# Score banks as one tensor, the maxima put first on VectorE, and results by halves, in a fused patch-embedding, attention and expert kernel

**Profiler page.** How to read it: one execution, slowest core, us unless ns; L and a number is a source line. 1 busy time by engine, 2 the same in 40 slices (tenths; PEclk the granted TensorE clock), 3 DMA queues, 4 the chain that set the end, 5 groups by cost and what they waited for, 6 DMA issues and landing times.

```text
span 429.5 us, 9225 instructions
## 1 busy us (share of the span) xinstructions
PE 399.2 (93%) x3677; PEld 345.2 (80%) x3677; DVE 245.7 (57%) x550; ACT 186.4 (43%) x327; POOL 153.9 (36%) x220
## 2 busy tenths in 40 slices
PE   2997989999899988989999999999999999999993
PEld 2786767777777866879988889999999999999982
DVE  4688766767858776624785236664453443435342
ACT  5334427556667555527733256232322322323230
POOL 3272224343543341377434223242333324233230
PEclk9999989999999999999999999999999999999999
DMA  7731000001201222132102012002031111121101
GB/s 201 208 111 75 13 3 22 3 16 67 75 19 61 76 76 37 33 95 67 74 22 46 23 23 81 30 22 49 22 67 43 37 30 22 45 66 46 22 0 43
DMA packets 12438, 22.21 MB, mean 52 GB/s; under 512 B 1939, under 2 KB 10559, under 8 KB 12268
## 3 DMA queue, kind: packets, MB, share of 16 engines
q1 hardware_dynamic: 12396, 21.63, 18.7%
HBM read 19.09 MB, written 1.93 MB: 49 GB/s over the span
## 4 chain that ended last, share of the span: by engine, by line
PE 69%; DVE 15%; POOL 5%; issue 4%; ACT 4%; DMA 2%; POOLq 0%; DVEq 0%; SPq 0%; ACTq 0%
PE ring L89 10%; PE ring L90 10%; PE ring L91 10%; PE proj_a L89 4%; PE proj_a L91 4%; PE proj_a L90 4%; DVE mx L1062 3%; PE ring L1525 3%; PE trans L89 3%; PE trans L90 3%; PE trans L91 3%; PE psY L1538 2%; POOL hf L654 2%; PE ring L1494 2%; DVE stats L934 2%
## 5 line engine op out<-in xcount | busy, mean ns | idle before, releaser
L654 POOL TENSOR_TENSOR hf<-sg,wu 128x456 f32<-128x456 f32 x64 | 74.7, 1173 | 146.3 <-DVE wu L1266 103.3
L89 PE MATMUL ring<-x2h,expert_w_hi 128*128 128x456 f32 x252 | 93.1, 369 | 0.2 <-DVE wu L1266 0.2
L90 PE MATMUL ring<-x2h,expert_w_lo 128*128 128x456 f32 x252 | 92.9, 369 | 0.0
L91 PE MATMUL ring<-x2l,expert_w_hi 128*128 128x456 f32 x252 | 92.3, 366 | 0.0
L1266 DVE TENSOR_TENSOR wu<-ring,wb 128x456 f32<-128x456 f32 x63 | 39.4, 632 | 78.7 <-PE ring L91 69.6
L877 ACT ACTIVATE sg<-ring 128x456 f32<-128x456 f32 x63 | 34.4, 550 | 101.5 <-PE ring L91 101.5
L1273 DVE TENSOR_TENSOR hl<-hf,hh 128x456 fp32r<-128x456 f32 x64 | 52.9, 835 | 30.3 <-ACT hh L884 27.2
L884 ACT CAST hh<-hf 128x456 fp32r<-128x456 f32 x64 | 36.2, 571 | 40.6 <-POOL hf L654 40.6
L89 PEld LDWEIGHTS ring<-x2h,expert_w_hi 128*128 128x128 f32 x252 | 47.3, 188 | 5.4 <-issue 0.7
L91 PEld LDWEIGHTS ring<-x2l,expert_w_hi 128*128 128x128 f32 x252 | 47.3, 188 | 4.8
L90 PEld LDWEIGHTS ring<-x2h,expert_w_lo 128*128 128x128 f32 x252 | 47.3, 188 | 4.4
(11 more groups left out here) (253 smaller groups left out, 724.9 us busy)
## 6 DMA issues: line engine op xcount, KB each, us to landing
wb<-routing_rows SPq DMA_DIRECT2D x32, 228.0 KB, 3.2
stage<-in_expert_weights SPq DMA_DIRECT2D x8, 768.0 KB, 4.2
praw<-in_patches SPq DMA_DIRECT2D x5, 324.0 KB
out_tokens<-res SPq DMA_DIRECT2D x4, 384.0 KB
h<-in_txt SPq DMA_DIRECT2D x2, 616.0 KB
raw<-in_attn_weights SPq DMA_DIRECT2D x1, 1024.0 KB, 15.4
wproj<-in_W_proj SPq DMA_DIRECT2D x1, 768.0 KB, 7.7
h<-emb SPq DMA_DIRECT2D x16, 36.0 KB
```

The source lines that it names most:

```text
L89: pe.matmul(out, whi, xhi, start=first, stop=False)
L90: pe.matmul(out, wlo, xhi, start=False, stop=False)
L91: return pe.matmul(out, whi, xlo, start=False, stop=last)
L654: pool.tensor_tensor(hf[m][:, :], sg[m][:, :], wu[m][:, :], ALU.mult).then_inc(hf_ready, 1)
```

**Timings so far.**

- median of 3 runs: 433.28 us (432.66 to 434.33)
- the profiled execution's own time: 431.2 us
- its span, first to last instruction or transfer: 429.5 us
- TensorE busy: 399.2 us, 93%
- TensorE busy from 173 to 422 us: 245.8 of 249.0 us
- VectorE busy: 245.7 us, 57%
- ScalarE busy: 186.4 us, 43%
- GpSimd busy: 153.9 us, 36%
- TensorE share of the chain that ended last: 69%
- granted TensorE clock, mean: 0.994

**Reference program.**

```python
c_kv = x @ W_dkv.T
q_lat = jnp.einsum('bqhd,hdl->bhql', q, k_eff)
attn = jnp.einsum('bhql,bkl->bhqk', q_lat, c_kv) / sqrt(hs)
attn = jnp.where(causal[None, None], attn, -jnp.inf)
attn = jax.nn.softmax(attn, axis=-1)
y_lat = jnp.einsum('bhqk,bkl->bhql', attn, c_kv)
y = jnp.einsum('bhql,hld->bqhd', y_lat, v_eff).reshape(B, T, C)
...
h = jax.nn.silu(gate) * up
e_out = jnp.einsum('beti,eid->betd', h, Wd)
out = jnp.einsum('bte,betd->btd', weights, e_out)
```

**Change tried.** It has four parts.

1. The two tensors of PSUM `ring0` and `ring1` become one of four banks. One instruction takes the maxima of an image (it was two, each of two banks) and one takes its exponentials (it was two). TensorE waits for the one instruction where it waited for each half.
2. On VectorE `maximum(n + 1)` is the first thing in each turn of the loop. `third_moments(n - 2)` moves from the top of turn n to its middle (even n) or its end (odd n, 4 and 6). The token moments are split into `token_stats` and `token_aggregates` and placed around the maxima; the moments of the last embedding tile go to the end of turn 2. `embeddings_normalised(4)` on ScalarE and `embeddings(4)` on GpSimd move from turn 1 to turn 2, `x2_norm(1)` from the top of turn 8 to turn 7.
3. `embed(5)` on TensorE is split 4 and 2 instead of 3 and 3.
4. The results go by halves of the columns, k = 0 and 1: a new semaphore `first_half_done` after m = 0 of the last `down` lets ScalarE copy that half while m = 1 runs, each half is transposed, added and written by itself. The two DMAs of a chunk are now 114 rows by 4 images by 128 columns each.

```diff
-        ring = [psum(f"ring{i}", 1024) for i in range(2)]
+        whole = psum("ring", 2048)
+        ring = [whole[:, i * 1024:(i + 1) * 1024] for i in range(2)]
...
-        def pair(a):
-            return ring[a][0:T, :].rearrange("p (b x) -> p b x", b=2)[:, :, 0:TC]
+        def banks():
+            return whole[0:T, :].rearrange("p (b x) -> p b x", b=NB)[:, :, 0:TC]
...
             def chunk_out(c):
-                sp.wait_ge(res_ready, 2 * c + 2)
-                for a, b in ((0, 96), (96, T)):
-                    sp.dma_start(out.rearrange("(c i) t n -> t c i n", i=4)[a:b, c:c + 1, :, :],
-                                 res[a:b, :, :].unsqueeze(1)).then_inc(out_sent, 16)
+                for k in range(2):
+                    cols = slice(k * 128, (k + 1) * 128)
+                    sp.wait_ge(res_ready, 2 * c + k + 1)
+                    sp.dma_start(out.rearrange("(c i) t n -> t c i n", i=4)[:, c, :, cols],
+                                 res[:, :, cols]).then_inc(out_sent, 16)
...
             def exponentials(n):
                 act.wait_ge(st_ps, n + 1)
                 after(act, pv_ps, n)
-                for a in range(2):
-                    act.activation(probs[:, 2 * a:2 * a + 2, :], pair(a), ACT.Exp).then_inc(exp_done, 1)
+                act.activation(probs[:, :, :], banks(), ACT.Exp).then_inc(exp_done, 1)
...
                 if n > 0 and e == 0:
-                    act.wait_ge(down_done, n)
-                    after(act, o_ps, c - 1)
+                    act.wait_ge(first_half_done, c)
+                    after(act, o_ps, 2 * (c - 1))
                     act.copy(oT[:, 0, :], trans[:, 0:TC]).then_inc(oT_ready0, 1)
...
             def maximum(n):
                 after(dve, m_ps, n)
                 dve.wait_ge(s_ps, n + 1)
-                for a in range(2):
-                    dve.tensor_reduce(mx[:, :].rearrange("p (i x) -> p i x", x=STRIP)[:, 2 * a:2 * a + 2, 0:NB],
-                                      pair(a).rearrange("p b (j k) -> p b j k", j=NB), AX.X, ALU.max).then_inc(max_done, 1)
+                dve.tensor_reduce(by_strip(mx[:, :])[:, :, 0:NB], banks().rearrange("p b (j k) -> p b j k", j=NB),
+                                  AX.X, ALU.max).then_inc(max_done, 1)
...
             embedded(5)
-            embedding_moments(5)
-            tokens_in(2)
-            dve.wait_ge(text_in[1], 16)
-            token_moments(6, 9)
-            seeds(5)
...
             for n in range(1, NI):
-                if n >= 2:
-                    third_moments(n - 2)
-                if n == 8:
-                    x2_norm(1)
                 if n + 1 < NI:
                     maximum(n + 1)
...
                     if n == 3:
-                        tokens_in(3)
-                        token_moments(9, 12)
-                        seeds(6)
+                        token_stats(10, 12, 1)
...
+                    if n == 4:
+                        tokens_in(4)
+                        step.join()
+                        token_stats(12, 14, 0)
+                    elif n == 6:
+                        tokens_in(5)
+                        token_stats(14, 16, 2)
+                    else:
+                        third_moments(n - 2)
...
+                if n >= 3 and (n % 2 == 1 or n in (4, 6)):
+                    third_moments(n - 2)
+                if n == 2:
+                    embedding_moments(5)
...
             def results(c):
-                dve.wait_ge(o_ps, c + 1)
                 after(dve, out_sent, 32 * c)
-                for half, ps in enumerate((proj_b, psY)):
-                    dve.tensor_tensor(res[:, 2 * half:2 * half + 2, :],
-                                      h[:, 4 * c + 2 * half:4 * c + 2 * half + 2, :],
-                                      ps[0:T, :].rearrange("p (i n) -> p i n", i=2), ALU.add).then_inc(res_ready, 1)
+                for k, ps in enumerate((proj_b, psY)):
+                    cols = slice(k * 128, (k + 1) * 128)
+                    dve.wait_ge(o_ps, 2 * c + k + 1)
+                    dve.tensor_tensor(res[:, :, cols], h[:, 4 * c:4 * c + 4, cols],
+                                      ps[0:T, :].rearrange("p (i n) -> p i n", i=4), ALU.add).then_inc(res_ready, 1)
...
             def scores(n):
-                for a in range(2):
-                    if n == 1:
-                        pe.wait_ge(max_done, a + 1)
-                    else:
-                        after(pe, exp_done, 2 * n - 3 + a)
-                    for i in (2 * a, 2 * a + 1):
...
+                if n == 1:
+                    pe.wait_ge(max_done, 1)
+                else:
+                    after(pe, exp_done, n - 1)
+                for i in range(NB):
...
             def outputs_transposed(c):
-                pe.wait_ge(oT_ready0, c + 1)
-                pe.wait_ge(oT_ready1, c + 1)
...
+                for k, (ps, copied) in enumerate(((proj_b, oT_ready0), (psY, oT_ready1))):
+                    pe.wait_ge(copied, c + 1)
+                    after(pe, res_ready, 2 * (c - 1) + k + 1 if c else 0)
+                    for m in range(4):
+                        last = pe.transpose(ps[0:T, m * 128:(m + 1) * 128], oT[:, k, m * T:(m + 1) * T], ident[:, :])
+                    last.then_inc(o_ps, 1)
```

More of the change, by code:

```diff
@@ L982, in embedding_moments, with token_stats, token_aggregates @@
                 moments([([z[0:width(t), t, :]], width(t), Z_COL[t])])
+            def token_stats(first, last, slot):
+                for j, i in enumerate(range(first, last)):
+                    step(dve.bn_stats(stats[0:T, slot + j, 0:6], h[:, i, :]))
+            def token_aggregates(first, last):
+                step.join()
+                for j, i in enumerate(range(first, last)):
+                    step(dve.bn_aggr(mv[0:T, H_COL[i], :], stats[0:T, j, 0:6]))
             def token_moments(first, last):
@@ L1232, in _ @@
                     maxima_out(n + 1)
+                if n == 1:
+                    token_aggregates(6, 9)
+                    seeds(5)
+                if n == 3:
+                    token_aggregates(9, 12)
+                    seeds(6)
                 divide(n - 1)
                 if n % 2 == 1:
+                    if n == 7:
+                        x2_norm(1)
                     if n in (7, 13):
@@ L1244, in _ @@
                 if n == 6:
[L1245 to L1247 removed]
+                    token_aggregates(12, NI)
                     seeds(8)
@@ L1387, in _ @@
             FIRST, SECOND = range(0, PT // 2), range(PT // 2, PT)
+            MOST, REST = range(0, 4), range(4, PT)
             pe.wait_ge(ident_ready, 1)
@@ L1513, in transposed_scores @@
                 pe.wait_ge(mdiag_ready, n + 1)
-                for a in range(2):
-                    if n + 1 < NI:
-                        pe.wait_ge(max_done, 2 * n + 3 + a)
-                    else:
-                        pe.wait_ge(exp_done, 2 * n - 1 + a)
-                    for i in (2 * a, 2 * a + 1):
-                        pe.matmul(bank(i)[0:T, 0:TC], keys[strip(i), :], mdiag[strip(i), :, :].rearrange("p j t -> p (j t)"),
-                                  start=True, stop=False, skip_group_check=True)
+                if n + 1 < NI:
+                    pe.wait_ge(max_done, n + 2)
+                else:
+                    pe.wait_ge(exp_done, n)
+                for i in range(NB):
+                    pe.matmul(bank(i)[0:T, 0:TC], keys[strip(i), :], mdiag[strip(i), :, :].rearrange("p j t -> p (j t)"),
+                              start=True, stop=False, skip_group_check=True)
                 triangles(causal_t)
@@ L1623, in _ @@
             tokens_transposed(1)
-            embed(5, FIRST)
+            embed(5, MOST)
             maxima_transposed(0)
@@ L1633, in _ @@
             tokens_transposed(2)
-            embed(5, SECOND)
+            embed(5, REST)
             for n in range(1, NI):
@@ L1712, in down @@
                                           hh[n % 2][:, k, :], hl[n % 2][:, k, :], e == 0 and k == 0, e == NE - 1 and k == 1)
+                    if m == 0 and e == NE - 1:
+                        last.then_inc(first_half_done, 1)
                 last.then_inc(down_done, 1)
             def outputs_transposed(c):
[L1716 to L1717 removed]
                 if c == 0:
                     pe.wait_ge(lg_ready, 3)
[L1720 removed]
                 if c == 1:
                     pe.wait_ge(wT_ready, 3)
[L1723 to L1727 removed]
+                for k, (ps, copied) in enumerate(((proj_b, oT_ready0), (psY, oT_ready1))):
[4 more added lines that the diff above has]
+                    last.then_inc(o_ps, 1)
             gate_up(0)
```

54 lines of the change are left out of this document (29 added, 25 removed).

**Outcome.** The edit saved 1.6% of the run time.

The changed kernel takes 425.79 us (median of 4 runs, 424.71 to 426.65), the kernel before beside it 432.97 (4 runs). The ratio is 0.9839, with a 95% interval of 0.9804 to 0.9874. The profiled execution took 425.33 us with a span of 423.6, where the sum in the prediction, made against the profiled execution before, gave 425.5. On the scale of the medians it had 427.6, a gain of 5.7 us; the medians lie 7.2 us apart.

The account below looks back on a forecast made before the run. TensorE was taken as the bound, through its idle stretches in attention and the end. Terms -3.0 - 1.5 - 1.4 + 0.4 - 0.6 + 0.4 = -5.7 us gave 425.5 us profiled, 427.6 as median; 8-in-10 range 424.5 to 431.5.

Parts of the forecast that it names:

- The bound: TensorE, busy 93% of the span; gains had to come from its idle stretches in attention or from the end.
- Image 1, -3.0: Attention, image 1: taking the maxima of image 2 first removes TensorE's stall and half clock, net -3.0 us.
- 0.6 given back: Attention, exponentials of image 2: ScalarE waits for GpSimd's later `scales(5)`, returning 0.6 us of image 1's gain.
- Images 4 and 7, -1.5 and -1.4: Attention: with moments moved from ahead of the maxima, transposed scores start 1.5 us sooner at image 4, 1.4 at 7.
- Routing, +0.4: Turn 14: third moments ahead of `combined` lengthen TensorE's wait by 0.42 us, less 0.05 from sooner maxima.
- One instruction for two, -0.6: Attention: single maxima and exponentials instructions each save 0.06 us, counted at ten places where TensorE waited.
- The end, +0.4: Result transfer: last DMA issued 1.05 us sooner, but 114 rows use six engines at 30 ns a piece.
- The clock: Attention, image 1: without a stall of that length no fall of the granted clock was expected.
- signs of being wrong: Last DMA's engine share near 1, clock falls at other places, or TensorE's gap before image 4's scores well over 0.8 us.
- the extra give-back in attention: Rival, attention: ScalarE's or similar waits return half of the 5.9 us at the three places; 430.5 us, chance 0.2.
- a piece at 57 ns: Rival, result transfer: a half-size piece costs as much as a whole one; 431.7 us, chance 0.12.
- The slower case: Rival: whole-instruction waits cause half-clock stretches of 1.7 us each, four cancelling attention's gain; 436.1 us with five, chance 0.06.

Follow-up runs that it names:

- order_only: Changed kernel with banks, instructions and end as before, so only the engines' new orders and the embed(5) split are new; ratio 0.9874 to the kernel before.
- image1_back: Changed kernel with image 1's moments, seeds and routing operations put back ahead of the loop; 429.15 us, ratio 0.9962 to the kernel before.
- combined_first: Changed kernel with `combined(0)` ahead of the third moments in turn 14; 424.12 us in one run.
- tail_only: Kernel before with only the results by halves of the columns, two DMAs of 114 rows; 432.35 us, ratio 1.0022.
- rows96: Changed kernel with each half's result transfer cut at row 96, four DMAs of 96 and 18 rows; 424.08 us, ratio 0.9841 to the kernel before.
- merge_only: Kernel before with only the four-bank tensor and one instruction each for an image's maxima and exponentials; 432.26 us, ratio 0.9998.
- image1_only: Kernel before with its moments, seeds and routing block moved from ahead of the loop to behind `maximum(2)` and `low_latents(2)`; 431.07 us, ratio 0.9964.
- best: Changed kernel with transfers cut at row 96, earlier aggregates and seeds, `combined(0)` before third moments, expert 5's low weights one step later; 422.48 us, ratio 0.9800 to before.
- gap_moved: Changed kernel with the low part of expert 5's weights one step later in GpSimd's order; 424.97 us, ratio 0.9861 to the kernel before.

**Why the prediction was right, and where not.**

**The bound.** TensorE's idle stretches in attention set the time, and the new orders are what moved them: order_only alone has the gain, and the parts without it have none. For image 1 it is VectorE's order by itself (image1_back); for images 4 and 7 that rests on the waits that are gone.

**Image 1, -3.0.** Measured -3.01 at the scores of image 4, and 3.04 to the end of attention when the block is put back; both figures hold one stretch at half clock. Its parts held too: the 2.5 us sooner start (2.57 us, counted to the second pair of matmuls), the scores of image 3 (3.64 for 3.6), ScalarE's wait behind `scales(5)`, and 0.6 given back.

**Images 4 and 7, -1.5 and -1.4.** Measured -1.54 and -1.48.

**Routing, +0.4.** The wait rose from 0.52 to 0.74, by 0.22: half the size. The place is right. By combined_first it is 0.32 of third moments, not 0.42, less 0.10 for the rest of the change, not 0.05.

**One instruction for two, -0.6.** This term failed. Its prices per instruction were exact (2.05 and 1.69), the worth wasn't: I let 0.06 count ten times. On ScalarE it came to 0.32 in all. On VectorE I argued from scores, where the first pair's lead bought nothing, to the transposed scores, where at image 3 it does: +0.27. The net is about -0.05. In the sum this hardly shows, since the other terms erred the other way: images 1, 4 and 7 brought -6.03 where the terms had -5.9, and the routing cost 0.22 where it had 0.4. Attention came to -5.92, and the prediction had -6.1.

**The end, +0.4.** Measured +0.34, the same in tail_only, with six engines and 31 ns a piece.

**The clock.** "With no stall of that length I expect no fall of the clock" held at image 1, where the window is at 1.00. It didn't hold for the kernel: a stretch at half clock turned up in the experts, behind a wait that was there before. It cost 1.04 us, and the prediction had named a fall at another place among its signs of being wrong. The part ahead of the first scores happened to be 1.33 shorter, so the total of the profiled execution, 425.33 for 425.5, is closer than the steps are. On the terms alone it is -5.6 for -5.7.

**The rivals.** Neither the extra give-back in attention nor a piece at 57 ns came. The slower case wanted four or more new stretches at half clock in attention; this trace has none there, although single waits grew to 1.4 us.

**What to carry to other kernels.**

When an engine holds both the step that others wait for and work that nobody waits for yet, put the awaited step first in every turn, and look for what else stands ahead of it there; doing it in one turn moved the stall to the next, behind a step that waited for GpSimd, and kept 1.2 of 3.0 us. Price a merged instruction at every place where its halves let somebody start, not at one of them: here 0.3 was won and 0.3 lost. When a transfer is cut another way, look at what its first dimension divides into before its bytes: 114 rows instead of 96 and 18 cost 1.9 us at the end.

**What the runs showed of the hardware.**

**Half clock comes behind the same wait in some executions and not in others.** Twelve of the 14 traces have the 1.70 us wait in the experts. Behind it the clock fell in six and stayed at 1.00 in six; the two without the wait had no fall. In rows96 the window behind the same wait reads:

```profile
186.20:189.60 3.40, 3.40 (x17) 3.11 (x18) 2.02 (x5) 1.35 (x4) 2.31 (x2) 1.00 0.14 53
```

17 matmuls stand in 3.4 us, where after, at 0.50, has 10. At the stall at image 1 of the old order (2.0 to 2.5 us in one or two waits) it fell in all four traces that have it (before, merge_only, tail_only, image1_back), in merge_only 0.43 us ahead of the stall's end. Behind the wait of 1.42 us ahead of the first scores, which all 14 have, it fell once (order_only). A stretch cost 1.1 us in experts and 1.4 to 1.6 in attention.

**The spread of one kernel goes with the clock in part.** In 49 executions of the kernel before, those with a mean granted clock of 0.997 have a median of 429.0 us (6), of 0.993 431.3 (13), of 0.986 433.2 (15). The profiled one had 0.994. But the clock isn't all of it: of the four executions of after, the two at 0.996 took 426.25 and 426.65 us and the two at 0.993 only 424.71 and 425.33, and image1_only went from 429.13 to 432.90 with all ten between 0.992 and 0.994. The part ahead of the first scores alone ranges over 3.1 us. `best`, without a wait of TensorE over 1.5 us from the first scores on and with no such stretch ahead of its last `down`, spread by 1.2 us over six runs. What decides in which executions the clock falls stays open.

**Taking a wait away can bring two others.** gap_moved took 1.70 us from TensorE and gave 1.55 back; the staging buffer came free later.
